# Four of the 32 products with C in each half: from VectorE to GpSimd, with the scan writing to SBUF

## What was changed

In units 0, 9, 16 and 24 of each half the scan writes its result over dBu in the unit's slot of `states`, not over `dA`. The carry is copied from the slot. GpSimd multiplies the slot by C in place, in its list two ticks behind the unit's, after the dBu product of that tick; VectorE skips these units' products. A semaphore of its own counts GpSimd's products; the sum over units and the reload of C wait for both counts. ScalarE's exponential two units later waits for the scan alone where the buffer's last unit is one of the four.

```diff
+POOL_UNITS = (0, 9, 16, 24)
+def products(u, k, by_pool):
+    here = sum((i in POOL_UNITS) == by_pool for i in range(k + 1))
+    return u * (len(POOL_UNITS) if by_pool else UNITS - len(POOL_UNITS)) + here
...
# TensorE, sum_y
-                pe.wait_ge(s_prod, u * UNITS + last_unit + 1)
+                pe.wait_ge(s_prod, products(u, last_unit, False))
+                pe.wait_ge(s_pool_prod, products(u, last_unit, True))
...
# ScalarE, save_carry and exps
-                nc.scalar.copy(carry[:, q, BLK * b + r, 2 * p:2 * p + 2], dA[:, k % 2, :, T - 1]).then_inc(s_carry, 1)
+                h = states[:, k % SLOTS, :, T - 1] if k in POOL_UNITS else dA[:, k % 2, :, T - 1]
+                nc.scalar.copy(carry[:, q, BLK * b + r, 2 * p:2 * p + 2], h).then_inc(s_carry, 1)
...
-                        act.wait_ge(s_prod, i - 1)
+                        if (k - 2) % UNITS in POOL_UNITS:
+                            act.wait_ge(s_scan, i - 1)
+                        elif k >= 2:
+                            act.wait_ge(s_prod, products(u, k - 2, False))
+                        else:
+                            act.wait_ge(s_prod, products(u - 1, k - 2 + UNITS, False))
...
# GpSimd
+                def times_c(k):
+                    b, p, r = k // 8, k // 4 % 2, k % 4
+                    if k == next(i for i in POOL_UNITS if i // 4 % 2 == p):
+                        pool.wait_ge(s_c[p], 64 * (u + 1))
+                    pool.wait_ge(s_carry, u * UNITS + k + 1)
+                    slot = states[:, k % SLOTS, :, :]
+                    nc.gpsimd.tensor_tensor(slot, slot, c_rep[:, 2 * p:2 * p + 2, :], ALU.mult).then_inc(s_pool_prod, 1)
...
                 for k in range(UNITS):
...
+                    if "scan" in parts and k - 2 in POOL_UNITS:
+                        times_c(k - 2)
...
# VectorE, scan and the ticks
-                    last = nc.vector.tensor_tensor_scan(dA[:, k % 2, j, :], dA[:, k % 2, j, :], states[:, k % SLOTS, j, :],
+                    h = states[:, k % SLOTS, j, :] if k in POOL_UNITS else dA[:, k % 2, j, :]
+                    last = nc.vector.tensor_tensor_scan(h, dA[:, k % 2, j, :], states[:, k % SLOTS, j, :],
                                                         carry[:, hh, BLK * b + r, n1:n1 + 1], ALU.mult, ALU.add)
...
-                    if k > 0 and "scan" in parts:
+                    if k > 0 and "scan" in parts and k - 1 not in POOL_UNITS:
                         times_c(u, k - 1)
```

More of the change, by code:

```diff
@@ L256, in mamba_pair_ffn_kernel @@
         s_prod = sem("C_times_h_done")
+        s_pool_prod = sem("C_times_h_done_by_pool")
         s_sum = sem("y_summed")
@@ L365, in load_rows @@
             def load_rows(u, q, kind, p, first):
-                rows, loaded, used = ((b_rep, s_b, s_dbu), (c_rep, s_c, s_prod))[kind]
+                rows, loaded = ((b_rep, s_b), (c_rep, s_c))[kind]
                 src = bc_scratch[q, kind * NS:(kind + 1) * NS, :].rearrange("(m n) t -> m n t", m=MS)[:, 2 * p:2 * p + 2, :]
-                saved, last_use = count(16 * (u + 1)), count((u - 1) * UNITS + 24 + 4 * p + 4)
+                last = 24 + 4 * p + 3
+                saved, dbu = count(16 * (u + 1)), count((u - 1) * UNITS + last + 1)
+                prod, pool_prod = count(products(u - 1, last, False)), count(products(u - 1, last, True))
                 if p == 0 and kind == 0:
                     sp.wait_ge(s_bc_saved, saved)
-                if not first:
-                    sp.wait_ge(used, last_use)
+                if kind == 0 and not first:
+                    sp.wait_ge(s_dbu, dbu)
+                if kind == 1 and not first:
+                    sp.wait_ge(s_prod, prod)
+                    sp.wait_ge(s_pool_prod, pool_prod)
                 for m in range(MS):
@@ L933, in times_c @@
                     b, p, r = k // 8, k // 4 % 2, k % 4
-                    if b == 0 and r == 0:
+                    if k == next(i for i in range(UNITS) if i not in POOL_UNITS and i // 4 % 2 == p):
                         dve.wait_ge(s_c[p], 64 * (uu + 1))
```

## The computation

```python
dA = jnp.exp(delta[..., None] * A)
dBu = delta[..., None] * Bm[:, :, None, :] * xc[..., None]
def step(h, inp):
    dA_t, dBu_t, C_t = inp
    h = h * dA_t + dBu_t
    return (h, jnp.einsum('bds,bs->bd', h, C_t))
...
y = jnp.swapaxes(ys, 0, 1) + xc * Dp
y = y * jax.nn.silu(z)
```

## Where the time went without the edit

| | before |
|---|---|
| median of 3 runs | 4766.6 us |
| profiled execution, its own time | 4769.01 us |
| its span in the trace | 4767.1 us |
| TensorE busy | 3723.7 us, 78% |
| VectorE busy | 4329.8 us, 91% |
| ScalarE busy | 2941.4 us, 62% |
| GpSimd busy | 3801.6 us, 80% |
| mean granted TensorE clock | 0.901 |

### One profiled run, no edit

The page is one execution under the profiler, slowest core; times in us unless marked ns, Lnnn a source line. Parts: engine busy times, 40 slices in busy tenths (PEclk is TensorE's granted clock), DMA queues, the critical chain, the costliest instruction groups (busy, mean ns, idle before and its releaser), DMA issues.

```text
span 4767.1 us, 60207 instructions
## 1 busy us (share of the span) xinstructions
PE 3723.7 (78%) x14592; PEld 2106.0 (44%) x14592; DVE 4329.8 (91%) x4525; ACT 2941.4 (62%) x6242; POOL 3801.6 (80%) x2316
## 2 busy tenths in 40 slices
PE   2446978878797887978788697887879788797878
PEld 0113534445353544535445353544535354453555
DVE  2999999999999999999999999999999999999951
ACT  4566666666666667666666766666666666766521
POOL 4888888798887888888888888878888888888731
PEclk6677989989898998989999898998989899898989
DMA  4544545554444544445454454555445455444522
GB/s 131 165 130 134 157 137 157 155 159 131 143 148 137 166 148 138 142 146 152 142 169 141 127 158 138 147 158 162 130 128 156 135 158 152 148 137 143 156 77 75
DMA packets 332317, 680.80 MB, mean 143 GB/s; under 512 B 86848, under 2 KB 88128, under 8 KB 331904
## 3 DMA queue, kind: packets, MB, share of 16 engines
q1 hardware_dynamic: 331904, 676.19, 48.0%
HBM read 583.58 MB, written 92.27 MB: 142 GB/s over the span
## 4 chain that ended last, share of the span: by engine, by line
PE 34%; DVE 26%; POOL 17%; issue 12%; SPq 5%; ACT 4%; DMA 2%; DVEq 1%; POOLq 0%; ACTq 0%
PE misc L463 31%; DVE dA L927 13%; POOL states L812 10%; DVE states L937 7%; POOL tmp L824 3%; PE y L463 3%; SPq L395 2%; DMA gate_up_w<-gu_scratch 1%; SPq L376 1%; ACT dA L619 1%; POOL xc L831 1%; DVE misc L973 1%; DVE misc L966 1%; DVE hid L959 1%; ACT tmp L642 1%
## 5 line engine op out<-in xcount | busy, mean ns | idle before, releaser
L812 POOL TENSOR_TENSOR states<-dd_rep,b_rep 128x1024 f32<-128x1024 f32 x1024 | 2404.8, 2361 | 488.0 <-PE y L463 486.4
L927 DVE TENSOR_TENSOR_SCAN dA<-dA,carry,states 128x512 f32<-128x512 f32 x2048 | 2592.3, 1277 | 90.9 <-ACT dA L619 81.3
L619 ACT ACTIVATE dA<-dd_rep,a_neg 128x512 f32<-128x512 f32 x2048 | 1331.4, 684 | 974.2 <-DVE states L937 918.4
L463 PE MATMUL misc<-xnT,gate_up_w 128*128 128x256 f32 x6144 | 1487.7, 400 | 208.7 <-DVE dd L976 132.8
L463 PEld LDWEIGHTS misc<-xnT,gate_up_w 128*128 128x128 f32 x6144 | 1208.3, 200 | 589.1 <-issue 246.5
L937 DVE TENSOR_TENSOR states<-dA,c_rep 128x1024 f32<-128x1024 f32 x1024 | 1233.2, 1204 | 0.0
L463 PE MATMUL y<-states,fold 128*32 128x512 f32 x4096 | 569.3, 679 | 548.6 <-DVE states L937 548.6
L463 PE MATMUL misc<-down_w,hid 128*128 128x512 f32 x1536 | 681.2, 595 | 20.7 <-DVE hid L959 20.7
L463 PE MATMUL misc<-x_in,in_w 128*128 128x512 f32 x1024 | 530.7, 646 | 98.6 <-ACT xnT L714 56.8
L463 PEld LDWEIGHTS y<-states,fold 128*32 128x32 f32 x4096 | 115.8, 118 | 884.9 <-issue 615.1
L463 PEld LDWEIGHTS misc<-down_w,hid 128*128 128x128 f32 x1536 | 288.0, 190 | 390.7 <-issue 385.1
(11 more groups left out here) (63 smaller groups left out, 2954.9 us busy)
## 6 DMA issues: line engine op xcount, KB each, us to landing
dd_rep<-dd_scratch SPq DMA_DIRECT2D x4096, 64.0 KB, 2.1
gate_up_w<-gu_scratch SPq DMA_DIRECT2D x384, 512.0 KB, 4.1
dd_scratch<-dd SPq DMA_DIRECT2D x128, 512.0 KB, 5.2
b_rep<-bc_scratch SPq DMA_DIRECT2D x256, 128.0 KB, 2.8
c_rep<-bc_scratch SPq DMA_DIRECT2D x256, 128.0 KB, 3.2
x_in<-xT_dram SPq DMA_DIRECT2D x32, 512.0 KB, 5.2
res<-x_dram SPq DMA_DIRECT2D x16, 1024.0 KB, 5.4
out_dram<-xn SPq DMA_DIRECT2D x16, 1024.0 KB, 4.4
```

The source lines that it names most:

```text
L463: return nc.tensor.matmul(out_, lhsT, rhs, start=(k == 0), stop=(k == n - 1), skip_group_check=True)
L619: nc.scalar.activation(dA[:, k % 2, j, :], dd_rep[:, r, 0, :], ACT.Exp, scale=a_neg[:, hh, BLK * b + r, 2 * p + j:2 * p + j + 1]).then_inc ...
L812: nc.gpsimd.tensor_tensor(states[:, k % SLOTS, :, :], dd_rep[:, r, 1, :].unsqueeze(1).broadcast_to([P, 2, T]), b_rep[:, 2 * p:2 * p + 2, : ...
L927: last = nc.vector.tensor_tensor_scan(dA[:, k % 2, j, :], dA[:, k % 2, j, :], states[:, k % SLOTS, j, :], carry[:, hh, BLK * b + r, n1:n1 ...
```

## A guess before measuring

VectorE was taken to set the pace, busy 275.4 of 288 us a chunk. About two thirds of its 9.6 us saving, 6.3 us over 16 chunks, gave 4767 - 100 = about 4665 us, range 4615 to 4725 us.

## Measured

The edit hardly moved the run time (+0.41%).

The changed kernel takes 4786.7 us (median of nine runs, 4780.7 to 4793.3) against 4767.2 us before (also nine runs): a ratio of 1.0041, with an interval of 1.0032 to 1.0050. It is slower by 0.4%.

What follows compares the result with a forecast made beforehand.

Steps and rivals of the forecast that it cites:

- What moves: Over 32 halves, 128 products leave VectorE, 154 us of its work; GpSimd gains 302 us at 2363 ns each.
- GpSimd's idle time and its lead of two ticks hide the added work: On GpSimd, much of the added 302 us falls into 486 us of slot waits; the lead, some 9 us, hides more.
- The delay would come through dBu and the hidden product: Behind units 9 and 16 GpSimd runs late; parts of its delay reach scans through dBu, feed-forward through hidden product.
- Two thirds of the saving is kept, 6.3 us a chunk: Of VectorE's 9.6 us a chunk, 6.3 us is gained over 16 chunks, some 100 us in all.
- The strongest way to the other side: After units 9, 16, 24 GpSimd sets pace: 227 us added against 154 saved, near 4840 us; slower over 0.3%: 0.07.

## Review

### Why the prediction was wrong

The prediction was 4665 us, faster by 100; measured were 4786.7 us, slower by 0.41% (0.32 to 0.50%).

- *What moves.* It counted 128 products, 154 us off VectorE and 302 us onto GpSimd at 2363 ns each. Right: GpSimd's product takes 2362 ns, and VectorE is busy 132 us less (its instructions overlap by some 0.1 us). Scans into SBUF cost the same, 1274 ns against 1278.
- *GpSimd's idle time and its lead of two ticks hide the added work.* This step failed, and it is the main cause of the slowdown. In total the idle time was there, and it fell by 266 us; but it isn't where the added work stands. The lead protects only dBu. The same ordered list holds the convolution sum, which ScalarE awaits with no slack (it already waited 0.19 us for it before), ahead of the exponentials that the scan needs. Unit 9's product stands in front of that sum, in a stretch of 36 us in which GpSimd was already busy for 35.6; its 2.36 us became 2.56 us of waiting on ScalarE and 2.61 on VectorE, a mean of +2.46 us a chunk in that tick, 39 us over 16 chunks. With that one product cut to 8 of its 512 columns, and all else of the change in place, the kernel took 4738.9 us, a ratio of 0.9936 to before: 48 us under the changed kernel. With all four cut, 4730.2 us.
- *The delay would come through dBu and the hidden product.* Wrong in its path. The profile puts 12 us of VectorE's waits directly to dBu; the delay arrives through ScalarE, as a longer wait for exponentials, and through the weights' DMA. Unit 24's product delays the dBu of unit 29 by 2.6 us against the scans, and SyncE, which issues the transfers of all inputs in one list, waits longer for dBu before it may refill the buffer that dBu and the exponentials read (360 us in all against 96, while its waits there for the exponentials fell from 353 to 155). The load of one slice of gate and up weights then lands 1.5 us later by the median, though it is issued at the same point; TensorE waits for it, and in 6 of 11 middle chunks goes on at a lower granted clock (0.57 over 4 us in the chunk read): the second half's first tick takes 1.93 us more in the mean. With unit 24's product cut, the kernel took 4769.8 us, 17 us less. That the transfers held back are what slows this load was not tested, and how the delays of units 9 and 24 combine there stays open: either cut alone removes most of these 1.93 us.
- *Two thirds of the saving is kept, 6.3 us a chunk.* Much too high even without GpSimd's cost: with all four products cut, 2.7 of 9.6 us a chunk were kept. VectorE was busy for 91% of the span, but in most of the ticks concerned another engine's list is as long. In unit 9's tick that is ScalarE's, 3.75 us from one pair of exponentials to the next: with unit 9 given back to VectorE the time is the same as with its product cut, 4740.4 us, and when, beside that product, two of ScalarE's taps in the tick were cut, the tick fell by 0.87 us. In unit 24's tick, too, VectorE waits for ScalarE, for the exponentials of the softplus (67 us in all ahead of that step against 52), and the tick falls by 0.04 us in the first half and 0.33 in the second. In the second half unit 0's 1.13 us are waited away two ticks later for TensorE's down projection (+1.27), and unit 16's 0.94 us one tick later for the gate (+1.05). The prediction had seen TensorE busy for all 36 us of a window there, and discounted too little for it.
- *The strongest way to the other side*, GpSimd as the pace behind units 9, 16 and 24 (4840 us), had the right direction, but not the cause: what costs is where unit 9 and, by less, unit 24 stand in GpSimd's list, not the pace of the engine as a whole. Locally it holds for unit 9 in the first half; unit 16 keeps its 1.14 us there, and with units 0 and 16 alone the kernel took 4740.5 us, faster than before by 0.66% (0.45 to 0.87%).

The Trainium skill, page "Perfetto Trace Analysis", section "Identifying the Most-Contended Engine", says to optimize the engine of the highest occupancy first. That engine is VectorE here, at 91%, and this case shows the limit of the rule: 132 us less of its busy time came with 157 us more of idle time.

### What to carry to other kernels

Before work is moved to an engine with idle time, look at what stands behind the new instruction in that engine's ordered list, and at how much slack the consumer of each of those results has; a lead on one product says nothing of the others. Check also, tick by tick, which other list is nearly as long as the one that gets relief, since that is where the saving ends. Where a unit stood mattered more here than how many there were: two well placed units gave 30 us, unit 24 beside them changed nothing, and unit 9 turned the gain into a loss of 20.

### What the runs showed of the hardware

VectorE's scan and product were not slowed by the added GpSimd products on the same buffers: 1277 and 1204 ns before, 1278 and 1205 after, with GpSimd busy for 290 us more. The Trainium skill, page "SBUF — State Buffer", section "Who interferes with whom", has VectorE and GpSimd share a port pair as an exclusive lock, for which a VectorE instruction with at most one SBUF input, outside the modes that use both ports, does not contend. For the product, which reads `dA` from PSUM and C from SBUF, the trace agrees (1204 and 1205 ns; 1197 to 1210 ns over all 1024 before, with GpSimd busy for 80% of the span).

A late weight load cost more than its wait: after 2.39 us of waiting, the same 16 matmuls took 5.38 us instead of 3.6, with the granted clock at 0.57 over those 4 us, and it returned to 1.00 afterwards. Waits of 2.1 us at the same place in the kernel before left it at 1.00.
